# Output projection 0, router, second norm and layer 1's attention as one stage, choices batched by eight token tiles

## What was changed

The barrier between layer 0's attention and its projection moves: the attention stage now ends with the normalized attention output of each unit stored to DRAM, and one new stage (`emit_mid`) does the output projection, the router, the gate, the second norm and layer 1's attention. The stores and loads of normalized tokens, of s and of y are gone; normalized tokens are recomputed from x. Scores have tokens on partitions, and the gates and both argmaxes are taken for eight token tiles at once. The spline parameters of a token's choice are gathered by matmuls of the one-hot choice with the parameter table, split into three bf16 parts, and only that choice is evaluated. Eight token tiles go through gate and norm before layer 1's units, the other eight between the first 16 units. Layer 1's weights are held in four buffers and loaded twice. The minimum with 1 and, in layer 0, the product with the cosine table go from GpSimd to VectorE; the two norms' 1/sqrt goes to GpSimd as a power. Lines of the diff are cut to the core; the old router stage is removed whole.

```diff
-            q.tensor_scalar(xnf[i % 2][:], xt[i % 4][:], rstd[:, i:i + 1], nb[:, i:i + 1],
-                            ALU.mult, ALU.add).then_inc(s_xnf, 1)
...
+        for c in range(1, NC - 3):
+            wait_full(q, ("P", 4 * c - 1))
+            q.dma_start(out=wb[(c + 3) % 4][:], in_=w_hbm[c + 3]).then_inc(s_w[(c + 3) % 4], 16)
...
-            q.dma_start(out=xn_tok_hbm[128 * i:128 * (i + 1), :], in_=xnf[i % 2][:]).then_inc(s_tst[i % 2], 16)
...
+        for u in range(U):
+            c, b = u // 4, u % 4
+            q.wait_ge(s_xo, u + 1)
+            q.dma_start(out=xoT_hbm[128 * c:128 * (c + 1), 512 * b:512 * (b + 1)], in_=xoT[u % 4][:]).then_inc(s_out[u % 4], 16)
...
-        q.wait_ge(s_wo, 16)
-        q.wait_ge(s_xo, U)
-        for t in range(NT):
-            pb = take(q, ("S", t))
-            for c in range(NC):
-                for ns in range(2):
-                    ins = q.matmul(pb[:, 512 * ns:512 * (ns + 1)], xoT[:, c, 128 * t:128 * (t + 1)],
-                                   wo[:, c, 512 * ns:512 * (ns + 1)], start=(c == 0), stop=(c == NC - 1))
-            ins.then_inc(full_of(("S", t)), 1)
...
+            q.wait_ge(s_tbf, i + 1)
             if i >= 2:
                 q.wait_ge(s_rope, i - 1)
+            q.tensor_tensor(tcb[i % 2][:], tbf[i % 2][:], cosb[:, 1024 * hb:1024 * (hb + 1)],
+                            ALU.mult).then_inc(s_tcb, 1)
...
+def mid_slots():
+    order = [("H", 0), ("H", 1), ("CS", 0), ("H", 2), ("H", 3), ("ST", 0), ("SC", 0), ("SC", 1), ("CM", 0),
+             ("TT", 0), ("PR", 0), ("TT", 1), ("PR", 1)]
+    for j in range(L1_LN0 + 2):
+        if j < L1_LN0:
+            order.append(("F", j))
+        if 1 <= j <= L1_LN0:
+            order.append(("S0", j - 1))
+        if j >= 2:
+            order.append(("L", j - 2))
...
+        if s < 16:
+            order.append(("F" if s % 2 == 0 else "S0", L1_LN0 + s // 2))
...
+        q.dma_start(out=cw1[:], in_=prm["cw1"].rearrange("(c p) o -> p c o", p=128)).then_inc(s_cw1, 16)
+        q.dma_start(out=cw2[:], in_=prm["cw2"].rearrange("(c p) o -> p c o", p=128)).then_inc(s_cw1, 16)
+        q.dma_start(out=gmean[:], in_=prm["gmean"][:]).then_inc(s_gm, 16)
+        q.dma_start(out=dirs[:], in_=prm["dirs"][:]).then_inc(s_dirs, 16)
+        q.dma_start(out=wo[:], in_=wout0_hbm.rearrange("(c p) o -> p c o", p=128)).then_inc(s_wo, 16)
+        for n in range(4):
+            q.dma_start(out=wb[n][:], in_=wqkv_hbm[n]).then_inc(s_w[n], 16)
...
+        def y_rstd(j):
+            q.wait_ge(s_mvy, j + 1)
+            if j >= 2:
+                q.wait_ge(s_z, j - 1)
+            q.tensor_scalar(vey[j % 2][:], mvy[j % 2][:, 1:2], EPS_FFN, None, ALU.add).then_inc(s_vey, 1)
+            q.wait_ge(s_vey, j + 1)
+            q.tensor_tensor(rsy[j % 2][:], vey[j % 2][:], nhalf[:], ALU.pow).then_inc(s_rsy, 1)
+
+        def x1_norm(j):
+            q.wait_ge(s_mv1, j + 1)
+            if j >= 2:
+                q.wait_ge(s_xnb, j - 1)
+            q.tensor_scalar(ve1[j % 2][:], mv1[j % 2][:, 1:2], EPS_LN0, None, ALU.add).then_inc(s_ve1, 1)
+            q.wait_ge(s_ve1, j + 1)
+            q.tensor_tensor(rs1[j % 2][:], ve1[j % 2][:], nhalf[:], ALU.pow).then_inc(s_rs1, 1)
+            q.wait_ge(s_rs1, j + 1)
+            if j >= 2:
+                wait_full(q, ("L", j - 2))
+            q.tensor_scalar(xnb[j % 2][:], xb[j % 4][:], mv1[j % 2][:, 0:1], rs1[j % 2][:],
+                            ALU.subtract, ALU.mult).then_inc(s_xnb, 1)
+
+        for j in range(E0 + 1):
+            if j < E0:
+                y_rstd(j)
+            if j == 1:
+                wait_front_done(q)
+                for i in range(3):
+                    q.memset(tok[i][:], 1.0).then_inc(s_init, 1)
+                for i in range(2):
+                    q.memset(stb[i][:], 0.0).then_inc(s_init, 1)
+            if j >= 1:
+                x1_norm(j - 1)
         for s in range(U):
...
+            if s % 2 == 0 and 2 <= s <= 24:
+                n = (s + 6) // 2
+                wait_full(q, ("V", s - 1))
+                q.dma_start(out=wb[n % 4][:], in_=wqkv_hbm[n % NC]).then_inc(s_w[n % 4], 16)
+            if s < 16:
+                if s % 2 == 0:
+                    y_rstd(E0 + s // 2)
+                else:
+                    x1_norm(E0 + s // 2)
+            if s == 16:
+                wait_full(q, ("S0", NT - 1))
+                q.dma_start(out=wo[:], in_=wout1_hbm.rearrange("(c p) o -> p c o", p=128)).then_inc(s_wo, 16)
...
-            q.wait_ge(s_e, s + 1)
-            q.tensor_scalar(eb[s % 2][:], eb[s % 2][:], 1.0, None, ALU.min).then_inc(s_min, 1)
...
+        q.dma_start(out=sig[:], in_=prm["sigraw"][:]).then_inc(s_sig, 16)
+        for h in range(2):
+            q.dma_start(out=xnT[:, :, HTL * h:HTL * (h + 1)], in_=xh0[:, :, HTL * h:HTL * (h + 1)]).then_inc(s_xn0[h], 16)
...
+        for j in range(NT):
+            q.wait_ge(s_x1, j + 1)
+            q.dma_start(out=x1_hbm[128 * j:128 * (j + 1), :], in_=xb[j % 4][:]).then_inc(s_xs[j % 4], 16)
+            if j == 3 or j == 7:
+                b = j // 4
+                wait_full(q, ("S0", j))
+                q.dma_start(out=xo0[:, :, 512 * b:512 * (b + 1)],
+                            in_=oh[:, :, 1024 + 512 * b:1024 + 512 * (b + 1)]).then_inc(s_xo0[b], 16)
+            if j + 4 < NT:
+                q.wait_ge(s_xs[j % 4], 16 * (j // 4 + 1))
+                q.wait_ge(s_xnb, j + 1)
+                q.dma_start(out=xb[j % 4][:], in_=x_hbm[128 * (j + 4):128 * (j + 5), :]).then_inc(s_x[j % 4], 16)
...
+        def router_scores(h):
+            pb = take(q, ("SC", h))
+            q.wait_ge(s_sigT, 1)
+            for t in range(8):
+                for k in range(NC):
+                    t0 = HTL * h + 128 * t
+                    ins = q.matmul(pb[:, 128 * t:128 * t + 72], xnT[:, k, t0:t0 + 128], sigT[:, k, :],
+                                   start=(k == 0), stop=(k == NC - 1))
+            ins.then_inc(full_of(("SC", h)), 1)
...
+        def choice_gather(h):
+            pb = take(q, ("PR", h))
+            q.wait_ge(s_sp, 5)
+            q.wait_ge(s_tohT, h + 1)
+            for t in range(8):
+                t0 = HTL * h + 128 * t
+                q.matmul(pb[:, 128 * t:128 * t + 65], tohT[:, t0:t0 + 128], sph[:], start=True, stop=False)
+                q.matmul(pb[:, 128 * t:128 * t + 65], tohT[:, t0:t0 + 128], spm[:], start=False, stop=False)
+                ins = q.matmul(pb[:, 128 * t:128 * t + 65], tohT[:, t0:t0 + 128], spl[:], start=False, stop=True)
+            ins.then_inc(full_of(("PR", h)), 1)
...
+        def directions(j):
+            pb = take(q, ("F", j))
+            if j == 0:
+                q.wait_ge(s_dirs, 16)
+                q.wait_ge(s_tohT, 2)
+            for ns in range(2):
+                ins = q.matmul(pb[:, 512 * ns:512 * (ns + 1)], tohT[:, 128 * j:128 * (j + 1)],
+                               dirs[:, 512 * ns:512 * (ns + 1)], start=True, stop=True)
+            ins.then_inc(full_of(("F", j)), 1)
+
+        def attn_project(j):
+            pb = take(q, ("S0", j))
+            b = (j // 4) % 2
+            if j == 0:
+                q.wait_ge(s_wo, 16)
+                q.wait_ge(s_small, 16 * NSMALL)
+            q.wait_ge(s_xo0[b], 16 * (j // 8 + 1))
+            for ns in range(2):
+                q.matmul(pb[:, 512 * ns:512 * (ns + 1)], ones_row[0:1, :], bout[0:1, 512 * ns:512 * (ns + 1)],
+                         start=True, stop=False)
+                for c in range(NC):
+                    t0 = 512 * b + 128 * (j % 4)
+                    ins = q.matmul(pb[:, 512 * ns:512 * (ns + 1)], xo0[:, c, t0:t0 + 128],
+                                   wo[:, c, 512 * ns:512 * (ns + 1)], start=False, stop=(c == NC - 1))
...
+        hidden(0)
+        hidden(1)
+        cluster_mean()
+        hidden(2)
+        hidden(3)
+        signature_transpose()
+        router_scores(0)
+        router_scores(1)
+        compress()
+        for h in range(2):
+            choice_transpose(h)
+            choice_gather(h)
+        for j in range(E0 + 2):
+            if j < E0:
+                directions(j)
+            if 1 <= j <= E0:
+                attn_project(j - 1)
+            if j >= 2:
+                ln_transpose(j - 2)
...
+            if s < 16:
+                if s % 2 == 0:
+                    directions(E0 + s // 2)
+                else:
+                    attn_project(E0 + s // 2)
...
+        def xn_tile(j):
+            q.wait_ge(s_x[j % 4], 16 * (j // 4 + 1))
+            if j >= 2:
+                q.wait_ge(s_x1, j - 1)
+            q.activation(ya[j % 2][:], xb[j % 4][:], AF.Identity, scale=rstd0[:, j:j + 1],
+                         bias=nb0[:, j:j + 1]).then_inc(s_xn, 1)
+
+        def silu_tile(j):
+            q.wait_ge(s_z, j + 1)
+            q.activation(ya[j % 2][:], ya[j % 2][:], AF.Silu).then_inc(s_g, 1)
...
+        for h in range(2):
+            wait_full(q, ("SC", h))
```

(256 more changed lines are left out.)

1100 lines of the change are left out of this document (260 added, 840 removed).

## What the kernel has to compute

```python
# per core: x is (2048, 1024); D = 1024, 16 heads, 64 router tiles in 8 clusters
xn = layernorm(x)
q, kv = rotary(xn @ Wq), rotary(xn @ Wkv)
s = softmax(q @ kv.T * 0.125) @ kv @ Wout + bout          # per head
cg = calibrate(xn @ cluster_sigs.T); tg = calibrate(xn @ sigs.T)   # sigmoid, 8-knot spline
c = argmax(cg); tile = 8 * c + argmax(tg[cluster c])
comp = tanh(gelu(xn @ cw1 + cb1) @ cw2 + cb2)             # 2 numbers a token
mag = relu(comp @ w1[tile] + b1[tile]) @ w2[tile] + b2[tile]
y = layernorm(xn + mag * directions[tile] * scale) * gamma + beta
x1 = x + s * silu(y)
xn1 = layernorm(x1)
q, k, v = split(xn1 @ w_qkv.T); q, k = elu(q) + 1, elu(k) + 1
s1 = causal_linear_attention(q, k, v) @ w_out.T
out = x1 + s1 * silu(ffn(xn1))                            # gated, three more layers of 4096
```

## Baseline

| what | value |
|---|---|
| median of 3 executions | 4644.65 us (4640.66 to 4861.65) |
| profiled execution | 4638.02 us, span 4636.4 us (core 1, the slowest; the others 4611.6 to 4636.4) |
| busy, share of span | TensorE 84%, VectorE 29%, ScalarE 24%, GpSimd 9% |
| chain that ended last | TensorE 74%, VectorE 8%, DMA 7%, ScalarE 5%, issue 4%, GpSimd 2% |

### One profiled run, no edit

How to read it: one execution, slowest core, us unless ns; L and a number is a source line. 1 busy time by engine, 2 the same in 40 slices (tenths; PEclk the granted TensorE clock), 3 DMA queues, 4 the chain that set the end, 5 groups by cost and what they waited for, 6 DMA issues and landing times.

```text
span 4636.4 us, 52032 instructions; the slowest of 8 cores (4611.6 to 4636.4 us)
## 1 busy us (share of the span) xinstructions
PE 3902.3 (84%) x19852; PEld 1644.5 (35%) x19852; DVE 1350.1 (29%) x1701; ACT 1121.6 (24%) x1254; POOL 419.6 (9%) x434
## 2 busy tenths in 40 slices
PE   3989999996441076777999999999989999999998
PEld 2422222222110033343444444444434444444443
DVE  3788888882336433331100000000121000000002
ACT  2357777772222122221110000000011100000000
POOL 4420010000000122210000000000000000000000
PEclk9989999998655577888999999999999999999999
DMA  7010000003017820005444444444554444444445
GB/s 219 14 24 1 1 1 1 1 1 119 0 54 246 226 73 1 32 19 137 77 79 73 81 74 75 80 73 80 132 125 74 81 73 78 77 74 81 73 77 133
DMA packets 78109, 340.82 MB, mean 74 GB/s; under 512 B 9117, under 2 KB 10654, under 8 KB 55216
## 3 DMA queue, kind: packets, MB, share of 16 engines
q0 software_dynamic: 36128, 217.40, 25.6%
q1 hardware_dynamic: 41744, 120.10, 7.8%
HBM read 479.36 MB, written 58.72 MB: 116 GB/s over the span
## 4 chain that ended last, share of the span: by engine, by line
PE 74%; DVE 8%; DMA 7%; ACT 5%; issue 4%; POOL 2%; SPq 0%; DVEq 0%; ACTq 0%; POOLq 0%
PE f_ps L2050 38%; PE f_ps L2028 10%; PE f_ps L2069 3%; PE d_ps L1641 3%; PE b_oz L596 3%; PE b_ps L574 3%; PE b_ps L526 2%; PE b_ps L561 2%; DVE b_mp L712 2%; POOL d_eb L1595 2%; PE b_oz L600 2%; PE b_ps L563 2%; DMA f_s1t<-i_s 1%; PE d_ps L1708 1%; ACT b_pt L650 1%
## 5 line engine op out<-in xcount | busy, mean ns | idle before, releaser
L2050 PE MATMUL f_ps<-f_hb,f_ws 128*128 128x512 bf16 x4096 | 884.4, 379 | 0.0
L2050 PE MATMUL f_ps<-f_h1b,f_ws 128*128 128x512 bf16 x4096 | 884.4, 379 | 0.0
L712 DVE TENSOR_REDUCE b_mp<-b_ps 128x2 f32<-128x1024 f32 x512 | 620.6, 1225 | 120.3 <-PE b_ps L574 118.6
L2122 DVE TENSOR_TENSOR f_tsl<-f_ps,f_s3b 128x512 f32<-128x512 f32 x32 | 22.0, 686 | 1916.8 <-PE f_ps L2069 1916.8
L650 ACT ACTIVATE b_pt<-b_ps 128x1024 bf16<-128x1024 f32 x512 | 520.2, 1023 | 217.7 <-PE b_ps L563 216.4
L2050 PEld LDWEIGHTS f_ps<-f_hb,f_ws 128*128 128x128 bf16 x4096 | 400.8, 98 | 483.3
L2050 PEld LDWEIGHTS f_ps<-f_h1b,f_ws 128*128 128x128 bf16 x4096 | 400.8, 98 | 483.3
L2028 PE MATMUL f_ps<-f_xn,f_ws 128*128 128x512 bf16 x2048 | 446.5, 381 | 48.4 <-DMA f_ws<-wall 29.5
L2028 PEld LDWEIGHTS f_ps<-f_xn,f_ws 128*128 128x128 bf16 x2048 | 201.2, 98 | 293.7 <-issue 55.0
L1978 POOL DMA_DIRECT2D f_ws<-wall x176 | 93.1, 529 | 2340.2 <-PE f_ps L2050 1686.8
L2095 ACT ACTIVATE f_hb<-f_ps,f_scc 128x1024 bf16<-128x1024 f32 x64 | 71.3, 1115 | 812.7 <-PE f_ps L2050 812.7
(11 more groups left out here) (236 smaller groups left out, 2743.3 us busy)
## 6 DMA issues: line engine op xcount, KB each, us to landing
f_ws<-wall POOLq DMA_DIRECT2D x176, 1024.0 KB, 7.9
b_xt<-x SPq DMA_DIRECT2D x16, 512.0 KB, 5.8
i_xn_tok<-b_xnf SPq DMA_DIRECT2D x16, 512.0 KB, 6.5
i_s<-b_s SPq DMA_DIRECT2D x16, 512.0 KB, 2.6
c_xnt<-i_xn_tok SPq DMA_DIRECT2D x16, 512.0 KB, 5.4
i_yscr<-c_y POOLq DMA_DIRECT2D x16, 512.0 KB, 4.0
c_xti<-x SPq DMA_DIRECT2D x16, 512.0 KB, 4.4
c_s0t<-i_s SPq DMA_DIRECT2D x16, 512.0 KB, 5.7
```

Of the source, the lines that this page charges most:

```text
L712: q.tensor_reduce(mp[u % 2][:, j // 4, :, j % 4], pslot(("M", i)).rearrange("p (h k) -> p h k", h=2), axis=AX, op=ALU.max).then_inc(s_max, 1)
L2050: ins = q.matmul(ps[g % 4][:, 512 * ns:512 * (ns + 1)], w[:, 128 * k:128 * (k + 1)], src[:, k * TH + 512 * ns:k * TH + 512 * (ns + 1)], st ...
```

## On the chip

The kernel now needs 9.1% less time.

The changed kernel takes 4221.9 us (median of 3; 4644.65 before), a ratio of 0.909 with a 95% interval of 0.905 to 0.913. The forecast was 4205 us with a range of 4125 to 4295. The profiled execution's slowest core spans 4220.4 us against 4636.4.

The account below looks back on a forecast made before the run. Between layer 0's attention loop and layer 1's FFN, serial chains, barriers and DRAM round trips were taken as the limit, no engine. The sum was 4644.65 - 400 (ahead of layer 1's loop) - 40 (loop), about 4205 us, range 4125 to 4295.

Parts of the forecast that it names:

- the middle: Ahead of layer 1's loop: it starts near 1225 instead of 1626, 400 us less, the start's 25 included.
- the terms for layer 1's loop: Layer 1's attention loop: 70 us gained by moving the minimum, 30 us given back for riding tiles and output projections, net 40.
- projections start 25 us earlier: Start of layer 0: without stores of normalized tokens sharing queues with tile loads, an estimated 25 us less.
- moving the rope product to VectorE is neutral: Layer 0's attention: the rope product moves from GpSimd to VectorE, taken as neutral in time.
- 100 us from barrier to the first gate tile, then 9.3 us a tile and a drain of 10: New middle stage: 100 us for barrier, loads, scores, gates and gathering; eight VectorE tiles 75 us; 10 us to drain.
- each unit gets 2.2 us shorter, 70 us in all: Layer 1's loop: the minimum leaves GpSimd (2.76 us) for VectorE, shortening each of 32 units' chains by 2.2 us.
- riding gives back 30 us: Layer 1's first 16 units: the other eight tiles and output projections ride there, giving back 30 us.
- The way to a slower end: FFN: denser stage lowers TensorE's clock to 0.83, 2,490 us become 3,000, kernel 4,715 us; slower by over 2%: chance 0.01.

## Review

### Why the prediction was right, and which of its terms were not

The forecast was 4205 us and the kernel took 4221.9 us, down from 4644.65. The total was right and the middle nearly so (376 us less ahead of layer 1's first unit, where 400 were forecast); the terms for layer 1's loop were both mis-sized, in opposite directions.

**The main cause.** The gain comes from the serial work between layer 0's attention loop and the FFN, where no engine was at its limit: from layer 0's last unit to layer 1's first it takes 211 us instead of 561, and layer 1's loop and tail take 474 us instead of 519. The change also shifts the gate work of eight token tiles from the first stretch into the second. With all 16 tiles kept ahead of the units none is shifted (only the second norm of eight tiles, which rode among the units before, then lies ahead of them too). The span is then 430 us shorter than before: 183 us of it lie between layer 0's last unit and the first gate tile, 59 in the 16 gate tiles, 162 in loop and tail, and the rest at the start. Runs isolate a part of each of the three.

The largest single part that a run isolates is the minimum with 1 in layer 1's units. Moved alone in the kernel before, it gives 100 us of kernel time (122 us of loop and tail on the core that was read); moved back alone in the kernel after, it costs 111 us (106 us of loop and tail). On GpSimd it took 2.76 us in each unit's chain (projection, exp, minimum, maximum, scores), on VectorE 0.44 us. Its own time is 75 us over 32 units; the rest comes with TensorE's clock. With the minimum back on GpSimd, TensorE is busy 181 us instead of 146 for the second 16 units. Behind the longer waits the granted clock over these units was 0.80 to 0.82 of full speed, that is part of the time at 1.2 instead of 2.4 GHz; with short waits it was 0.99 to 1.00. The Trainium skill, "TensorE: Matmul & The Clock Gate", in "A second HAM failure mode: psum-queue depth-cycling", tells of another kernel in which small pauses between groups of matmuls, there from cycling through PSUM banks, cost clock. The windows here agree on pauses and clock, 0.80 against 0.99 with the minimum on the one engine or the other, though what makes the pauses is another thing.

**The other parts, by runs.** Taking choices tile by tile instead of eight tiles at once costs 49 us, 41.5 of them ahead of the first gate tile. Splitting the gate into two passes, with y through DRAM and x loaded twice, costs 44 us, 36 of them in the passes. Letting half the tiles ride among the units gains nothing: with all 16 tiles ahead of the units the kernel takes 4207.6 us, no more than with riding.

**The parts read from rows, not tested alone.** The start is 28 us shorter, with no stores of normalized tokens among the tile loads. From layer 0's last unit to the router's first matmul it takes 24.5 us instead of 92.7, mostly because the output projection (55.4 us by itself before) now lies inside the gate tiles. The router stage is 116.5 us shorter, of which about 42 is the batching; evaluating only the chosen spline is the likeliest other part, since those passes took 54 us before (1309.30 to 1362.94) and from the last choice's transpose to the first gate tile it is now 7.0 us. Some 28 us there stay open. The gate of the 16 tiles, with the second norm of eight, took 263.7 us before; with the second norm of all 16 it takes 241 us in two passes and 204.5 in one, so 23 us there stay without a run of their own.

**Step: projections start 25 us earlier.** 27.9 us. Right.

**Step: moving the rope product to VectorE is neutral.** Projections and attention loop take 978.9 us against 976.6. Right.

**Step: 100 us from barrier to the first gate tile, then 9.3 us a tile and a drain of 10.** From the last unit's store to the first gate tile it took 112.5 us, and the eight tiles with drain took 98.3 us instead of 85; layer 1 started at 1250.9, not 1225. Two causes show in the trace; no run changed either. First, ScalarE and VectorE waited until 1093.88 for a mask of 64 KB, last of nine small loads issued behind 4 MB of activations, though the first half of the hidden layer was there at 1073.7; the mask was issued at 1065.06 and landed 28.7 us later. Second, a tile cost 12.2 us, not 9.3. The forecast's own figures, six passes of 1.2 us and four statistics of 0.68, add up to 9.9 us and not 9.3; the kernel has five such passes, and VectorE was busy 9.2 us a tile, 75% of that stretch. TensorE's granted clock there was 0.73, so that eight matmuls of a tile's output projection took 3.5 us where they took 1.8 at the full clock. It also waited for GpSimd's normalization, which took 3.80 us instead of the 1.19 us in the kernel before. Waits from 1160 to 1250 us, within the eight tiles (us in total, times, longest):

```profile
PE d_ps L1157 <- POOL d_xnb L985: 24.5, 5, 5.5
...
DVE d_ya L1515 <- PE d_ps L1149: 8.3, 3, 4.3
```

**Step: each unit gets 2.2 us shorter, 70 us in all.** The duration was right (2.33 us) and the worth was not: the step took the clock as given. It is 100 to 122 us, by the runs that moved the minimum alone.

**Step: riding gives back 30 us.** The forecast let the other eight tiles ride in the first 16 units for 30 us. It costs these units 112 us, 15.2 us each against 8.2 with nothing riding. Set against the 122 us that the minimum alone gives, the 45 us that the loop got shorter leave 77 us given back, net of the normalization that rode there before. The estimate fits the units' old pace of 13.9 us, at which VectorE was busy 36% of the time: with the minimum back on GpSimd, the first 16 units, where the tiles ride, took 274 us and the second 16 took 236, only 38 us less. With the minimum on VectorE it is 243 and 166 us, 77 us apart: the gaps had gone with the minimum, and the tiles' passes stand in the chain. The forecast's net of 40 us for the loop (measured 45) was luck: the two errors nearly cancel.

**The way to a slower end.** The forecast feared a lower granted clock through the FFN. The FFN kept its time (2490.5 and 2495.5 us) and its granted clock (0.99 before and after).

### What to carry to other kernels

Price an operation on a chain by what the engines behind it do while they wait: 2.3 us on GpSimd cost over 3 us a unit, because TensorE's granted clock was 0.80 with the longer wait and 0.99 without. Work put "in the gaps" of a loop is only free if the gaps are still there after the other half of the same change; work out the loop's new pace first, then what rides on it. Small operations in a dependent series start nearly as far apart on one tile as on eight (0.27 and 0.33 us), and the whole series of 13 took 3.5 us for one tile and 5.9 us for eight, so batch them.

### What the runs showed of the hardware that was not expected

GpSimd's time for one pass over 128x1024 differed by more than three times with the operations in it. These are multiply-then-add from fp32 in the kernel before, the minimum there, and subtract-then-multiply in the kernel after (mean ns behind the busy us):

```profile
L1588 POOL TENSOR_SCALAR d_xnb<-d_xt,d_rstd,d_nb 128x1024 bf16<-128x1024 f32 x8 | 9.6, 1194 | 36.9 <-DVE d_nb L1816 31.3 <-ACT d_rstd L1746 5.6
...
L1595 POOL TENSOR_SCALAR d_eb<-d_eb 128x1024 bf16<-128x1024 bf16 x2 | 5.5, 2775 | 11.3 <-ACT d_eb L1764 11.3
```

```profile
L985 POOL TENSOR_SCALAR d_xnb<-d_xb,d_mv,d_rs 128x1024 bf16<-128x1024 f32 x16 | 60.8, 3797 | 3.8 <-POOL d_rs L981 3.8
```

The normalization x * rstd + nb took 1.19 us; the same result as (x - mean) * rstd took 3.80 us, in every tile. No run changed that form alone.

The rope product was 2.12 us on GpSimd and the sum behind it 2.1 us on VectorE while both ran; with both on VectorE each took 0.69 us, and the minimum, one bf16 tensor and a constant, 0.43 us. The Trainium skill, "VectorE: DVE Perf Modes", in "The perf-mode tier table", gives two times the base rate for a bf16 `tensor_tensor` in SBUF and four times for a `tensor_scalar`; the 0.69 and 0.43 us here agree.

ScalarE loads a table at each switch between SiLU and exp, 16 times in the first 16 units at 1.28 us, eight of them between a unit's projection and its exp, and seven of these lie in the chain of waits. The Trainium skill, "ScalarE: Activation LUTs", in "What ACT_TABLE_LOAD costs", gives 1283 ns for the load; the trace's mean is 1283 ns.
